# Retention layer with a gated int8 projection: where VectorE's sine product stands, and when a head's weights are fetched

## The edit

VectorE does `side` of the unit and the two floors of the second half before the sine product, in place of after it. The 3 MB of a head's weights go in three transfers in place of two (query and key; the first half of value and gate; the second half). They are issued in units 0, 1 and 2 of the head before, each after that unit's two `factor` calls, where both were issued at the start of unit 0. TensorE waits for one semaphore more.

```diff
+    s_wvg2 = [sem("wvg_in0_late"), sem("wvg_in1_late")]
...
-        g.dma_start(out=wvg[0], in_=d_wvg[0].rearrange("p (c f) -> p c f", c=8)).then_inc(s_wvg[0], 16)
+        for k in range(2):
+            g.dma_start(out=wvg[0][:, 4 * k:4 * k + 4, :],
+                        in_=d_wvg[0][:, 2048 * k:2048 * k + 2048].rearrange("p (c f) -> p c f", c=4)
+                        ).then_inc((s_wvg, s_wvg2)[k][0], 16)
...
         for u in range(NU + 1):
-            if u % 4 == 0 and u < 28:
-                h = u // 4 + 1
-                if h >= 2:
-
-                    g.wait_ge(s_fill, 6 * u)
-                p = h % 2
-                g.dma_start(out=wqk[p], in_=d_wqk[h].rearrange("p (c f) -> p c f", c=8)
-                            ).then_inc(s_wqk[p], 16)
-                g.dma_start(out=wvg[p], in_=d_wvg[h].rearrange("p (c f) -> p c f", c=8)
-                            ).then_inc(s_wvg[p], 16)
...
             if u >= 1:
                 factor(2 * u - 1)
+            if u < 28 and u % 4 < 3:
+                h = u // 4 + 1
+                p = h % 2
+                if h >= 2:
+
+                    g.wait_ge(s_fill, 6 * (4 * h - 4))
+                if u % 4 == 0:
+                    g.dma_start(out=wqk[p], in_=d_wqk[h].rearrange("p (c f) -> p c f", c=8)
+                                ).then_inc(s_wqk[p], 16)
+                else:
+                    k = u % 4 - 1
+                    g.dma_start(out=wvg[p][:, 4 * k:4 * k + 4, :],
+                                in_=d_wvg[h][:, 2048 * k:2048 * k + 2048].rearrange(
+                                    "p (c f) -> p c f", c=4)
+                                ).then_inc((s_wvg, s_wvg2)[k][p], 16)
...
-            if u < NU:
-                rope_sin(u)
+            side(u)
             if u == NU:
                 ffn_drain(1)
             if a >= 0:
                 floor(4 * a + 2)
                 floor(4 * a + 3)
-            side(u)
+            if u < NU:
+                rope_sin(u)
...
             if tg == 0 and k == 2:
                 t.wait_ge(s_wvg[h % 2], 16 * (h // 2 + 1))
+                t.wait_ge(s_wvg2[h % 2], 16 * (h // 2 + 1))
```

## The computation

```python
xn = layernorm(x)
# retention, 8 heads, key dim 128, value dim 256
q, k, v, g = xn @ wq, xn @ wk * 128**-0.5, xn @ wv, xn @ wg
qr = q * cos + rotate_every_two(q) * sin
kr = k * cos + rotate_every_two(k) * sin
qk = (qr @ kr.T) * mask              # per head, decaying and causal
qk = qk / clip(abs(qk.sum(-1)), 1.0, None)
out = qk @ v
out = out * rsqrt(mean(out * out, -1) + 1e-5)
s = (silu(g) * out) @ wo
# gate: int8 quantisation of xn (per row) and rhs (per column)
acc = round(xn / ls).astype(int8) @ round(rhs / rs).astype(int8)
y = x + s * silu(acc * ls * rs)
```

## Baseline

| | |
|---|---|
| time, median of 3 | 700.29 us (699.91 to 800.72) |
| the profiled execution | 701.37 us |
| its span, slowest core | 699.6 us (cores 685.3 to 699.6) |
| TensorE busy | 616.8 us, 88% |
| of it 1024 products of L772, 8 to a fill | 250.8 us, 1.96 us a fill |
| VectorE busy | 361.7 us, 52% |
| ScalarE busy | 286.5 us, 41% |
| GpSimd busy | 140.8 us, 20% |
| mean granted TensorE clock, by core | 0.972 to 0.984 |
| share of the chain that ended last | PE 74%, DMA 13%, DVE 5% |

### One profiled run, no edit

How to read it: one execution, slowest core, us unless ns; L and a number is a source line. 1 busy time by engine, 2 the same in 40 slices (tenths; PEclk the granted TensorE clock), 3 DMA queues, 4 the chain that set the end, 5 groups by cost and what they waited for, 6 DMA issues and landing times.

```text
span 699.6 us, 11937 instructions; the slowest of 8 cores (685.3 to 699.6 us)
## 1 busy us (share of the span) xinstructions
PE 616.8 (88%) x3568; PEld 322.3 (46%) x3568; DVE 361.7 (52%) x715; ACT 286.5 (41%) x739; POOL 140.8 (20%) x216
## 2 busy tenths in 40 slices
PE   0464768899979979998998999999989999999997
PEld 0232434445535545554554554555544444444443
DVE  4253673266557655647657566566564433434321
ACT  1241435445636545454554555455553222212110
POOL 2220331111111111111121121112221222222223
PEclk9988889999999999999999999999999999999999
DMA  8992000712521261261262153126571223323211
GB/s 182 287 263 79 1 15 16 136 46 80 104 89 47 63 161 28 68 122 61 61 136 77 45 126 101 46 66 163 99 191 28 76 86 101 115 76 105 91 46 75
DMA packets 22988, 65.74 MB, mean 94 GB/s; under 512 B 2960, under 2 KB 3216, under 8 KB 21776
## 3 DMA queue, kind: packets, MB, share of 16 engines
q1 hardware_dynamic: 18080, 47.98, 21.5%
q0 software_dynamic: 4416, 16.78, 14.2%
q10 hardware_dynamic: 432, 0.23, 0.1%
HBM read 64.98 MB, written 8.39 MB: 105 GB/s over the span
## 4 chain that ended last, share of the span: by engine, by line
PE 74%; DMA 13%; DVE 5%; issue 3%; ACT 2%; SPq 2%; POOL 0%; DVEq 0%; POOLq 0%; ACTq 0%
PE psP L772 25%; PE psO L939 16%; PE psP L769 13%; DMA sw_r<-qk_r 10%; PE psP L854 8%; PE psT L736 5%; DMA zt_r<-x_tm 3%; PE psO L818 3%; PE psS L835 2%; SPq L270 1%; PE psO L811 1%; PE psC L784 1%; ACT xn_r L599 1%; DVE sw_r L441 1%; DVE zs L422 1%
## 5 line engine op out<-in xcount | busy, mean ns | idle before, releaser
L772 PE MATMUL psP<-wt_r,xn_r 128*128 128x512 bf16 x1024 | 250.8, 389 | 0.0
L772 PEld LDWEIGHTS psP<-wt_r,xn_r 128*128 128x128 bf16 x1024 | 99.7, 100 | 98.0 <-issue 9.0
L769 PE MATMUL psP<-xn_r,wt_r 128*128 128x512 bf16 x512 | 124.1, 387 | 5.4 <-ACT xn_r L599 5.4
L939 PE MATMUL psO<-xn_r,zt_r 128*128 128x512 bf16 x512 | 114.9, 379 | 0.0
L319 POOL TENSOR_TENSOR ep<-ep 128x2 f32<-128x2 f32 x64 | 23.2, 362 | 365.6 <-DVE ep L413 365.6
L632 ACT CAST vt<-psP 128x256 bf16<-128x256 f32 x128 | 47.8, 373 | 114.1 <-PE psP L772 85.3
L623 ACT CAST qk_r<-psP 128x512 bf16<-128x512 f32 x64 | 37.6, 587 | 100.3 <-PE psP L769 100.3
L939 PEld LDWEIGHTS psO<-xn_r,zt_r 128*128 128x128 bf16 x512 | 49.6, 98 | 57.3
L769 PEld LDWEIGHTS psP<-xn_r,wt_r 128*128 128x128 bf16 x512 | 48.9, 99 | 58.6 <-issue 9.9
L357 POOL TENSOR_TENSOR wt_r<-sw_r,wt_r 128x512 f32<-128x512 f32 x32 | 40.4, 1262 | 125.2 <-DVE sw_r L584 125.2
L736 PE MATMUL psT<-idb,stg 128*128 128x128 bf16 x320 | 28.0, 238 | 42.1 <-DVE stg L385 39.5
(11 more groups left out here) (67 smaller groups left out, 633.4 us busy)
## 6 DMA issues: line engine op xcount, KB each, us to landing
zt_r<-x_tm SPq DMA_DIRECT2D x16, 512.0 KB, 28.1
wt_r<-wvg POOLq DMA_DIRECT2D x8, 1024.0 KB, 13.1
sw_r<-qk_r SPq DMA_DIRECT2D x64, 128.0 KB, 2.4
xs<-x_tm SPq DMA_DIRECT2D x16, 512.0 KB, 3.5
wt_r<-x_tm SPq DMA_DIRECT2D x16, 512.0 KB, 3.8
out<-wt_r SPq DMA_DIRECT2D x32, 256.0 KB, 2.0
wt_r<-wqk POOLq DMA_DIRECT2D x8, 512.0 KB, 6.7
xs<-rhsT SPq DMA_DIRECT2D x8, 512.0 KB, 3.5
```

Source lines behind the costliest of these rows:

```text
L769: ins = t.matmul(b[:, 0:512], wqk[h % 2][:, c, 128 * k:128 * k + 128], xnT[:, tg, c, :], start=(c == 0), stop=(c == NC - 1))
L772: ins = t.matmul(b[:, 0:512], xnT[:, tg, c, 128 * (k - 2):128 * (k - 2) + 128], wvg[h % 2][:, c, :], start=(c == 0), stop=(c == NC - 1))
L939: ins = t.matmul(ps_o[n % 3][:, 0:512], zT[:, c, 128 * i:128 * i + 128], wo[:, c, 512 * hf:512 * hf + 512], start=(c == 0), stop=(c == 15))
```

## Forecast, written ahead of the run

TensorE, busy most of the time, was taken as the bound, with only its waits to win: 18.2 us of waits + 5 slow fills + 4 at the start = 27, less 3, so 24 us gained: 676 us, range 664 to 690.

## Measured

Run time went down by 4.7%.

The changed kernel took 667.11 and 668.17 us, against 699.91 to 702.02 us for the kernel before. The ratio is 0.9528, 95% interval 0.9487 to 0.9568: 4.7% faster. On another chip the changed kernel later had a median of 668.0 us, ratio 0.9526 (0.9489 to 0.9562).

What follows compares the result with a forecast made beforehand.

Steps and rivals of the forecast that it cites:

- The waits at the head changes: TensorE's waits past the start, 8.0 us for rotated queries and keys plus 10.2 us for masked scores, both go: 18.2 us.
- slow fills: After a head-change wait TensorE runs below full rate (fill 2.57 us against mean 1.96): 1 us in each of five changes, 5 us.
- The start: First swap takes 15.98 us behind x and two heads' weights; moving two of head 1's three megabytes back gains 4 us.
- Each transfer, issued late in its unit, is gone before the next swap needs the queues: Issued after its unit's second factor, a transfer takes an estimated 6.5 us, half of 13.1, and clears before the next swap.
- The credit given to VectorE's order: At head changes, VectorE reaches the sine product late, with side work and floors done; shares credit for removing 18.2 us of waits.
- The deduction of 3 us, for what other waits take back: 3 us taken off the summed gain of 27 us because other waits would grow, leaving 24 us.
- The way to the other side: Sine product behind floors ends after TensorE's next first fill: 0.5 us in some 31 units, head-change gain lost, 716 us; slower by over 2%: 0.03.

## Looking back

### Why the prediction was right, and where its steps were off

The prediction gave 676 us, 664 to 690, and faster by over 2%. The kernel took 667 to 668 us. The direction and the mechanism held; 33.2 us came on the slowest core where 24 were counted.

**The main cause.** Before, the 3 MB of a head's weights were issued together, 4.6 us ahead of the swap of halves that the rotation needs. That swap then landed with the last weights, after about 10 us instead of 2.4, and TensorE waited up to twice at each head change. Sent one megabyte per unit, they hold no swap up. With the transfers alone spread out, and VectorE's order as before, the kernel took 671.3 us against 704.6 beside it, ratio 0.9547, which is nearly all of the 0.9528 of the whole change; with VectorE's order alone it took 692.0, ratio 0.983. The other part of the gain has the same cause at the start of the kernel: with the weights of the second head put back there alone, the time was 678.7 us, ratio 0.9648.

**The waits at the head changes: right.** The prediction counted 18.2 us of waits and 5 us of slow fills behind them, 23.2 in all, and on the slowest core the middle stretch (unit 4 to unit 30) became 25.5 us shorter (365.96 to 340.47). Of the slow fills it took a little too little, five changes of 1 us: in that stretch TensorE's busy time for the same instructions fell by 7.2 us, at six changes. At the one shown it was granted 0.50 and 0.81 for some microseconds after it had stood. The sum holds for the slowest core only, which is the one that the time goes by; the median core gained 15.9 us in this stretch.

**The start: right in kind, the term that was mis-sized.** Counted were 4 us, for the first swap's 15.98 us in the chain and a part of TensorE's wait for the normalised tiles; it was 9.9. The swap itself became only 3.2 us shorter (15.98 to 12.8). What the prediction left out is that its second half is also issued 7.4 us earlier (42.52 to 35.09): SyncE had stood 6.78 us at the issue of its first half (0.53 with the change), and the x tiles land sooner without head 1's weights beside them (21.8 against 28.1 us). TensorE's wait for the first rotated keys, 6.3 us, is gone, and that for normalised tiles is 2.7 us shorter. The prediction also took two of head 1's three megabytes as moved away from the start. All three are: the first is now issued at 44.7 us, where it was at 26.0. With head 1's weights alone put back to the start, the kernel took 678.7 us, ratio 0.9648, and its first scores came at 60.6 us as before. The first stretch (to unit 4) with it was 125.83 us, the whole 9.9 us and 1 more.

**Each transfer, issued late in its unit, is gone before the next swap needs the queues: wrong, and without harm.** The late place in the unit is 3.7 us ahead of the next swap, and a transfer takes 6.2. Such a swap landed after 3.0 us instead of 2.4. With the spread transfers issued early in the unit the time was the same (667.9 against 668.0 us), and with all three together at the late place it was 680.3 (ratio 0.9652). What counts is how much is in flight ahead of the swap.

**The credit given to VectorE's order: wrong.** The prediction had the change take the waits away by two things, the spread transfers and VectorE's new order. By itself it does take away the wait for masked scores (9.0 to 10.2 us on every core), since the mask no longer stands behind side work and z tiles; but that wait exists only while the swap is late. With the transfers spread there is next to nothing left for it to take at the head changes: 0.8 and 0.7 us of waits with the old order, 0.5 and 0.5 with the new, and the middle stretch is the same to 0.1 us. What it may be worth is 0.2% of the time, within the noise.

**The deduction of 3 us, for what other waits take back: nothing answers to it.** The last stretch, from unit 30 to the end, is 2.2 us longer on the slowest core, but that is a difference between two cores: over all eight its median is 209.6 us in both kernels. So the deduction did not come true by its reason; without it the sum would have been 27 us, nearer to the 33.

**The way to the other side** (the sine product behind the floors ends after TensorE's next first fill, 0.5 us in each unit, 716 us) did not happen: on the slowest core TensorE waited for the rotated keys once, 0.5 us. But the margin is thin: 1.1 us in a unit with the rounding of `rhs`.

### What to carry to other kernels

Here a short transfer on the critical path was delayed by the bytes that were in flight ahead of it, not by how its neighbours on the engine were ordered. So spread bulk loads over the time that there is, and look for the few slow units that a median hides. Before crediting a reordering of an in-order engine, ask whether it stands only because of something else that the same change removes. And prefetches at the very start compete with the loads that the first work needs; here the one for the second head could go 19 to 69 us later at no cost. Last, compare stretches over all cores before a difference between the slowest core of one run and that of another is put down to the change.

### What the runs showed of the hardware

Under load the swap did not share the DMA engines evenly with the weights. At the head change of the kernel before shown above the engines' mean busy share was about full from 182 to 194 us, and two swaps of 128 KB, issued some 4 us behind the weights, landed 0.7 us after the last of 3 MB.

```profile
182.00:186.00 4.00, 4.00 (x27) 2.23 (x25) 1.69 (x5) 2.31 (x7) 0.00 (x0) 1.00 0.87 131
186.00:190.00 4.00, 4.00 (x24) 2.10 (x22) 1.95 (x4) 2.07 (x8) 1.21 (x2) 1.00 1.03 142
190.00:194.00 4.00, 4.00 (x32) 2.29 (x31) 0.00 (x0) 2.72 (x8) 0.00 (x0) 1.00 0.96 237
```

By queue (packets, MB, share of the 16 engines), from 187 to 190 us, when both halves of the swap had been issued (q0 has GpSimd's weights, q1 what SyncE issues: the swap, and the block of `rhs` behind it):

```profile
q0 software_dynamic: 46, 0.38, 100.5%
q1 hardware_dynamic: 2, 0.00, 0.4%
```

Only from 192 to 194 us were most of the packets SyncE's (163, to 33 of the weights). In the changed kernel it is the same on a smaller scale: the swap issued at 183.0 and 183.5 has no packet up to 184.5, while the weights have 116 from 182 on, and it lands at 186.5, 1.0 us after them. The Trainium skill, "DMA: Bandwidth & Descriptors", section "Queues, rings and completion order", says that each DMA engine takes turns between its queues a whole packet at a time. This trace does not show such turns between these two queues: 46 packets to 2 in 3 us. Why (the size of the weights' packets, or a read or write side that was backed up) no run here shows.

The cores of the kernel before differed by 14.3 us, though all run the same program on the same amount of data. The wait for masked scores was alike on all (9.0 to 10.2 us between 120 and 620 us), that for the rotated keys ran from 0.9 to 9.8 us in the same time. In the changed kernel's profile both are under 1 us on every core, and the cores lie within 3.3 us. So the metric, the slowest core, gained more than a typical core: in the profiled executions the median core went from 692.2 to 664.2 us, by 28 us, where the slowest gained 33. Why the same transfers hold a swap up longer on some cores was not tried.
